# Attention behind the last scan of a Mamba-and-MoE-attention kernel: two sets of buffers, three token tiles under way, and its modulation on VectorE

## The diff under test

`alone` gets other offsets: TensorE's queue now runs S(i+2), FOa(i), PV(i+1), FO(i), OT(i+1), PT(i+2) and so on. `room` gives, in the epilogue, two sets of buffers taken in turn, which lie in hst, dtb and dub, the scan's buffers; there mixed rows have their own transposed buffer, apart from probT. Waits for the tile before become waits for the tile two before, and tile 0 waits until the last scan has been read. In the epilogue the modulation l_h is taken out of GpSimd's work and put ahead of l_lg in VectorE's. On GpSimd FO(i) and M(i+1) have the same key, 7i + 16.5, and the longer name goes first.

```diff
-    order = {"S": -4, "E": -3, "PT": 0, "PV": 3, "M": 4, "OT": 5, "FOa": 6, "FO": 6}
+    order = {"S": 0, "E": 4, "PT": 5.5, "PV": 8, "M": 9.5, "OT": 12, "FOa": 14.5, "FO": 16.5}
     rest = [p for p in pieces if p[0] not in order]
...
         }
+    at = next(i for i, p in enumerate(rows["DVE"]["epilogue"][0]) if p[0] == "l_lg")
+    rows["DVE"]["epilogue"][0][at:at] = [p for p in rows["POOL"]["epilogue"][0] if p[0] == "l_h"]
     home, turn = {}, 0
...
+        heads = (prob, probT, mixed, probT, attn[:], mxs[:], rsum[:])
+        tails = []
+        for n in range(2):
+            v0, v1, v2 = [v[:, n].rearrange("p j t -> p (j t)") for v in (hst, dtb, dub)]
+            tails.append((v0[:, 0:L], v0[:, L:2 * L].rearrange("p (k t) -> p k t", k=NT),
+                          v1[:, 0:L].rearrange("p (k c) -> p k c", k=NT),
+                          v1[:, L:2 * L].rearrange("p (k t) -> p k t", k=NT),
+                          v2[:, 0:HD], v2[:, HD:HD + 4], v2[:, HD + 4:HD + 6]))
+        def room(seg, i):
+            return (1, *heads) if seg != "epilogue" else (2, *tails[i % 2])
         hT = [ctx.enter_context(nc.psum_tensor(f"hT{i}", [P, 512], F32)) for i in range(HRING)]
...
         WEIGHTS = []
+        def modulate(eng, b, i, mod, s_mid, s_end):
+            v = bufh[:, 2 * i:2 * i + 2, :]
+            eng.tensor_tensor(v, v, mod[:, 1:2, :].broadcast_to([P, 2, D]), ALU.mult).then_inc(s_mid, 1)
+            eng.wait_ge(s_mid, done(b, 4, i))
+            eng.tensor_tensor(v, v, mod[:, 0:1, :].broadcast_to([P, 2, D]), ALU.add).then_inc(s_end, 1)
...
             def PT(b, s, i, bk, tn, seg):
+                _, prob, *_r = room(seg, i)
                 take(tn)
...
             def PV(b, s, i, bk, tn, seg):
+                _, _p, probT, *_r = room(seg, i)
                 take(tn)
...
             def OT(b, s, i, bk, tn, seg):
+                _, _p, _t, mixed, *_r = room(seg, i)
                 take(tn)
...
             def FOa(b, s, i, bk, tn, seg):
+                mixT = room(seg, i)[4]
                 take(tn)
...
                 for k in range(NT // 2):
-                    pe.matmul(bk[0][:, 0:D], probT[:, k, :], wo[:, k, :], start=(k == 0), stop=False)
+                    pe.matmul(bk[0][:, 0:D], mixT[:, k, :], wo[:, k, :], start=(k == 0), stop=False)
             def FO(b, s, i, bk, tn, seg):
+                mixT = room(seg, i)[4]
                 for k in range(NT // 2, NT):
-                    mm = pe.matmul(bk[0][:, 0:D], probT[:, k, :], wo[:, k, :], start=False, stop=(k == NT - 1))
+                    mm = pe.matmul(bk[0][:, 0:D], mixT[:, k, :], wo[:, k, :], start=False, stop=(k == NT - 1))
                 mm.then_inc(pe_["FO"], 1)
...
             def E(b, s, i, bk, tn, seg):
+                n, prob, _t, _m, _x, _a, mxs, rsum = room(seg, i)
                 act.wait_ge(tk_["S"], done(b, 8, i))
-                if i:
-                    act.wait_ge(s_ri, done(b, 8, i - 1))
+                if i >= n:
+                    act.wait_ge(s_ri, done(b, 8, i - n))
                 v = prob[:, 0:(i + 1) * P]
...
             def PT(b, s, i, bk, tn, seg):
+                _, _p, probT, *_r = room(seg, i)
                 act.wait_ge(pe_["PT"], done(b, 8, i))
...
             def OT(b, s, i, bk, tn, seg):
+                mixT = room(seg, i)[4]
                 act.wait_ge(pe_["OT"], done(b, 8, i))
                 for h in range(2):
-                    ins = act.activation(probT[:, 4 * h:4 * h + 4, :], bk[h][:].rearrange("p (k t) -> p k t", k=4),
+                    ins = act.activation(mixT[:, 4 * h:4 * h + 4, :], bk[h][:].rearrange("p (k t) -> p k t", k=4),
                                          ACT.Copy)
...
-            def modulate(b, i, mod, s_mid, s_end):
-                v = bufh[:, 2 * i:2 * i + 2, :]
-                pool.tensor_tensor(v, v, mod[:, 1:2, :].broadcast_to([P, 2, D]), ALU.mult).then_inc(s_mid, 1)
-                pool.wait_ge(s_mid, done(b, 4, i))
-                pool.tensor_tensor(v, v, mod[:, 0:1, :].broadcast_to([P, 2, D]), ALU.add).then_inc(s_end, 1)
-
             def p_h(b, s, i, *_):
...
                 pool.wait_ge(s_modp, 16 * (b + 1))
-                modulate(b, i, modp, s_ph1, s_ph)
+                modulate(pool, b, i, modp, s_ph1, s_ph)
...
-            def l_h(b, s, i, *_):
+            def l_h(b, s, i, bk, tn, seg):
+                if seg == "epilogue":
+                    return
                 pool.wait_ge(s_ln, done(b, 2, i // 2))
                 pool.wait_ge(s_modl, 16 * (b + 1))
-                modulate(b, i, modl, s_lh1, s_lh)
+                modulate(pool, b, i, modl, s_lh1, s_lh)
...
-            def M(b, s, i, *_):
+            def M(b, s, i, bk, tn, seg):
+                n, _p, _t, mixed, _x, attn, *_r = room(seg, i)
                 pool.wait_ge(tk_["PV"], done(b, 8, i))
-                if i:
-                    pool.wait_ge(pe_["OT"], done(b, 8, i - 1))
+                if i >= n:
+                    pool.wait_ge(pe_["OT"], done(b, 8, i - n))
                 w = rw[:, i, :].rearrange("p (k e) -> p k e", k=NT)
                 pool.tensor_tensor(mixed.rearrange("p k (e d) -> p k e d", e=2),
-                                   attn[:].unsqueeze(1).unsqueeze(1).broadcast_to([P, NT, 2, HD]),
+                                   attn.unsqueeze(1).unsqueeze(1).broadcast_to([P, NT, 2, HD]),
                                    w.unsqueeze(3).broadcast_to([P, NT, 2, HD]), ALU.mult).then_inc(s_mix, 1)
...
+            def l_h(b, s, i, bk, tn, seg):
+                if seg == "epilogue":
+                    dve.wait_ge(s_ln, done(b, 2, i // 2))
+                    dve.wait_ge(s_modl, 16 * (b + 1))
+                    modulate(dve, b, i, modl, s_lh1, s_lh)
             def l_lg(b, s, _k, bk, tn, seg):
...
             def S(b, s, i, bk, tn, seg):
+                n, prob, _t, _m, _x, _a, mxs, _r = room(seg, i)
                 dve.wait_ge(pe_["S"], done(b, 8, i))
-                if i:
-                    dve.wait_ge(pe_["PT"], done(b, 8, i - 1))
+                if i >= n:
+                    dve.wait_ge(pe_["PT"], done(b, 8, i - n))
+                elif seg == "epilogue":
+                    dve.wait_ge(s_turn, B * SLOTS)
                 if i == 0:
...
                 dve.wait_ge(s_s, done(b, 16, 2 * i + 1))
-                if i:
-                    dve.wait_ge(s_exp, done(b, 8, i - 1))
+                if i >= n:
+                    dve.wait_ge(s_exp, done(b, 8, i - n))
                 dve.tensor_scalar(mxs[:, 3:4], mxs[:, 2:3], -(HD ** -0.5), None, ALU.mult).then_inc(tk_["S"], 1)
...
             def PV(b, s, i, bk, tn, seg):
+                n, _p, _t, _m, _x, attn, _mx, rsum = room(seg, i)
                 dve.wait_ge(s_exp, done(b, 8, i))
...
                 dve.wait_ge(pe_["PV"], done(b, 8, i))
-                if i:
-                    dve.wait_ge(s_mix, done(b, 8, i - 1))
-                dve.tensor_scalar(attn[:], bk[0][:, 0:HD], rsum[:, 1:2], None, ALU.mult).then_inc(tk_["PV"], 1)
+                if i >= n:
+                    dve.wait_ge(s_mix, done(b, 8, i - n))
+                dve.tensor_scalar(attn, bk[0][:, 0:HD], rsum[:, 1:2], None, ALU.mult).then_inc(tk_["PV"], 1)
...
                        "l_st": l_st,
-                       "l_lg": l_lg, "l_gt": l_gt, "q": q, "S": S, "PV": PV, "FO": FO},
+                       "l_h": l_h, "l_lg": l_lg, "l_gt": l_gt, "q": q, "S": S, "PV": PV, "FO": FO},
                  core, lambda: [read_out(B - 1, q) for q in range(SLOTS - READ, SLOTS) if q % J in FWD])
```

## The program it belongs to

```python
x = x + ga * mamba_both_ways(layernorm(x) * (1 + ca) + sa)       # the scans
h = layernorm(x) * (1 + cb) + sb                                  # l_n, then the modulation l_h
rw = gating(h, sim_matrix, gates)                                 # l_lg, l_gt: weights of 16 experts per token
q, k, v = (einsum('bte,bted->btd', rw, einsum('btc,ecd->bted', h, w)) for w in (q_proj, k_proj, v_proj))
scores = where(causal, einsum('bqd,bkd->bqk', q, k) / 8, -inf)    # S
attn = einsum('bqk,bkd->bqd', softmax(scores), v)                 # E, PT, PV
mixed = attn[:, :, None, :] * rw[..., None]                       # M
x = x + gb * einsum('bted,edc->btc', mixed, o_proj)               # OT, FOa, FO
```

## Baseline

| | before |
|---|---|
| median of 3 runs | 4877.92 us (4876.69 to 4884.95) |
| the profiled execution | 4878.47 us |
| its span | 4875.9 us |
| TensorE busy | 4251.6 us (87%) |
| VectorE busy | 4193.7 us (86%) |
| GpSimd busy | 3538.0 us (73%) |
| ScalarE busy | 2956.9 us (61%) |
| last residual of the last scan on GpSimd ends | 4639.7 |
| modulation of the last batch, on GpSimd | 4648.07 to 4658.38 |
| expert products q on TensorE | 4667.4 to 4753.1 |
| attention of the last batch, first S to last FO add | 4756.9 to 4873.7 |

### One profiled run, no edit

The page is one execution under the profiler, slowest core; times in us unless marked ns, Lnnn a source line. Parts: engine busy times, 40 slices in busy tenths (PEclk is TensorE's granted clock), DMA queues, the critical chain, the costliest instruction groups (busy, mean ns, idle before and its releaser), DMA issues. The chain is left out here.

```text
span 4875.9 us, 72553 instructions
## 1 busy us (share of the span) xinstructions
PE 4251.6 (87%) x22704; PEld 3132.3 (64%) x22704; DVE 4193.7 (86%) x5936; ACT 2956.9 (61%) x5136; POOL 3538.0 (73%) x2993
## 2 busy tenths in 40 slices
PE   4777788998899888998889988999889988899786
PEld 1455456775677656776567756776567765677585
DVE  1888899988999889998899889998899988998941
ACT  3666665667655676566755676556765666656501
POOL 3767877688766897768876788678976688767611
PEclk7888899999999999999999999999999999999887
DMA  2111111111111111111111111111111111111100
GB/s 68 39 38 43 47 51 51 48 52 56 51 45 53 57 47 46 51 51 51 47 53 50 48 48 60 45 55 54 51 42 50 51 53 52 51 49 49 42 29 18
DMA packets 149157, 236.35 MB, mean 48 GB/s; under 512 B 19592, under 2 KB 70792, under 8 KB 147376
## 3 DMA queue, kind: packets, MB, share of 16 engines
q1 hardware_dynamic: 148784, 231.72, 15.2%
HBM read 205.40 MB, written 26.26 MB: 48 GB/s over the span
## 5 line engine op out<-in xcount | busy, mean ns | idle before, releaser
L1438 POOL TENSOR_TENSOR binp<-dub,brow 128x512 f32<-128x512 f32 x2048 | 2576.0, 1275 | 842.5 <-DVE hst L1660 689.1
L1289 ACT ACTIVATE dec<-dtb,aneg 128x512 f32<-128x512 f32 x2048 | 1398.3, 689 | 981.6 <-DVE hst L1660 973.9
L1067 PE MATMUL hT<-ident,hst 128*128 128x128 f32 x8192 | 1282.2, 286 | 355.0 <-DVE acc L1640 312.0
L1067 PEld LDWEIGHTS hT<-ident,hst 128*128 128x128 f32 x8192 | 983.2, 146 | 834.1 <-DVE hst L1660 451.6
L1660 DVE TENSOR_TENSOR_SCAN hst<-dec,carry,binp 128x512 f32<-128x512 f32 x1024 | 1288.1, 1271 | 151.4 <-ACT dec L1289 91.1
L1660 DVE TENSOR_TENSOR_SCAN hst<-dec,binp 128x512 f32<-128x512 f32 x1024 | 1225.9, 1210 | 178.3 <-ACT dec L1289 71.7
L1640 DVE SCALAR_TENSOR_TENSOR acc<-hT,ct,acc 128x512 f32<-128x512 f32 x1536 | 1115.5, 726 | 61.4 <-PE hT L1067 56.9
L1005 PE MATMUL side<-wexp,h2T 128*128 128x192 f32 x3800 | 709.1, 332 | 17.1 <-DVE bufh L1591 13.6
L1005 PEld LDWEIGHTS side<-wexp,h2T 128*128 128x128 f32 x3800 | 622.3, 193 | 51.6 <-DVE bufh L1591 27.8
L894 PE MATMUL side<-upad,cdiag 128*128 128x512 f32 x1024 | 478.5, 597 | 4.1 <-issue 3.1
L1269 ACT ACTIVATE wgt<-hT,ct 128x512 f32<-128x512 f32 x512 | 345.2, 674 | 23.6 <-PE hT L1067 23.1
(11 more groups left out here) (219 smaller groups left out, 4809.7 us busy)
## 6 DMA issues: line engine op xcount, KB each, us to landing
brow<-b_scratch SPq DMA_DIRECT2D x512, 256.0 KB, 3.2
wexp<-in_wqkv SPq DMA_DIRECT2D x64, 384.0 KB, 4.2
hyt<-partial_scratch SPq DMA_DIRECT2D x128, 128.0 KB, 2.9
bufx<-in_x SPq DMA_DIRECT2D x8, 1024.0 KB, 5.7
partial_scratch<-bufx SPq DMA_DIRECT2D x8, 1024.0 KB, 5.8
partial_scratch<-hyt SPq DMA_DIRECT2D x64, 128.0 KB, 1.8
wexp<-in_wo SPq DMA_DIRECT2D x8, 1024.0 KB, 5.9
out<-ft SPq DMA_DIRECT2D x64, 128.0 KB, 1.8
```

Source lines behind the costliest of these rows:

```text
L1067: mm = pe.transpose(hT[hbank(q)][:, j * P:(j + 1) * P], hst[:, i % 2, j, t * P:(t + 1) * P], ident[:])
L1289: act.activation(dec[r % DRING][:], dtb[:, s % 2, j, :], ACT.Exp, scale=aneg[s // 2][:, j, n:n + 1]).then_inc(s_dec, 1)
L1438: pool.tensor_tensor(binp[:, r % RING, :], dub[:, s % 2, j, :], brow[:, i % BROWS, :], ALU.mult)\
```

## On the chip

About level: a run takes 0.37% less time than it did.

| | before | after |
|---|---|---|
| median | 4880.62 us (4876.69 to 4884.95, 5 runs) | 4860.39 us (4856.67 to 4865.59, 5 runs) |
| ratio, 95% interval | | 0.9963 (0.9950 to 0.9976) |
| the profiled execution, its span | 4878.47, 4875.9 us | 4858.48, 4856.7 us |
| last residual of the last scan ends | 4639.7 | 4636.8 |
| first product of the modulation to the gate's first matmul | 12.3 us | 7.4 us |

The ratio is 18 us less (12 to 24), and the kernel is faster by 0.37%. Between the two traces the span is 19.2 us shorter: 4.9 us in the modulation, 0.6 us in the gate and the expert products, 10.9 us in the attention, and 2.8 us ahead of all of them, where the scans run the same instructions in both kernels.

What follows compares the result with a forecast made beforehand. The change acts only behind the last scan, about 236 us, where modulation and attention set the end. Savings of 5 (modulation), 5.5 (attention waits) and 3 (clock) sum to 13.5 us, giving 4865 us, range 4857 to 4871.

Steps and rivals of the forecast that it cites:

- Modulation: Behind the last scan, four pairs of GpSimd operations move to VectorE, a pair about 1.4 us instead of 2.57: 5 us less.
- Waits in the attention: TensorE's idle time over seven tiles falls from 28.8 to 23.9 us, 5 less, plus 0.5 at the start; 3.2 us a tile stays.
- The clock: In the attention, one long wait a tile instead of three leaves one slow stretch over OT, PT, S: 3 us less, uncertain by 5.
- The way to the other side: In the attention, 3.2 us waits keep TensorE at 1.2 GHz; S and PT double, about 16 us more; FO slow throughout: 4885 us.

Runs made afterwards that it cites:

- run 5: Not a label: in "a run 5 us above the median" the 5 counts microseconds; the run is the profiled execution of the unchanged kernel before, 4878.47 us.

## Afterwards

### Why the prediction was right in its sum and wrong in one step

The prediction was 4865 us, range 4857 to 4871; the kernel took 4860.39 us. What made it faster, as far as the traces and runs show it: moving the modulation of the last batch from GpSimd to VectorE took 4.9 us off the path, and the new order of the attention pieces, with its buffers, took 4.9 us off TensorE's idle time there (35.2 to 30.3 us). Each came back in every trace of a kernel that had it. On top the clock returned 6 us in one trace of the changed kernel and 1 us in another. The two sure parts were forecast by their cause and nearly to size. That the total fell inside a range of 14 us is in part luck: 10.4 us of the gain are accounted for in both traces of the changed kernel, 13.5 were forecast, two series of runs gave 18 and 16, and the kernel before alone spread over 22 us (4863.77 to 4885.38).

- **Modulation, forecast 5 us less.** Measured 4.9: from the first product to the gate's first matmul 12.3 us before, 7.4 us after, and 12.3 us again with only the modulation put back on GpSimd. A product of 128x512 took 1.26 us on GpSimd and 0.69 us on VectorE, 1.8 times. The Trainium skill, "GPSIMD Engine Reference", section "3.1 Elementwise — side-by-side cycle accounting", gives 1.96 times for an addition over rows of 2048 f32; the trace agrees in kind, at 1.8 for rows of 512.

- **Waits in the attention, forecast 5.5 us less, with one of 3.2 us a tile left.** Measured 4.9 us less, with 3.27 us left ahead of each OT, the transposes of the mixed rows M. In tiles 1 to 7 the waits fell from 28.8 to 24.1 us, where 23.9 were forecast, and in tile 0 by 0.3 us, where 0.5 were forecast. The forecast named the cause: on GpSimd M(i+1), whose input was ready, sorted behind the addition of FO(i), which cannot start before TensorE has ended FO(i) and VectorE has scaled it. The order had removed TensorE's waits for ScalarE's two copies (21.2 us to 1.2 us, of which 4.5 us had been the next tile's exponential standing ahead of the copy) and given back most of it here (11.2 us to 26.2 us). With M moved ahead of that addition, and nothing else, the wait fell to 0.72 us for seven tiles, the attention from 105.9 to 75.6 us (17.5 us of idle time and 12.8 us that the clock returned), and the ratio to the kernel before from 0.9963 to 0.9902 (0.9885 to 0.9918).

- **Which part of the change saves the waits.** The order, not the second set of buffers. The forecast spoke of the order alone and did not say so outright. With both sets and the old order the attention took 115.8 us with 34.4 us of idle time; with the new order and one set TensorE's idle time was 30.2 us, as with two, and the kernel took 4857.82 us where the changed kernel took 4859.88 us beside it. That single set still had a buffer of its own for the transposed mixed rows; the order without it was not run. No wait of TensorE in the new order ends on a buffer of the tile before.

- **The clock, forecast 3 us less, uncertain by 5, from a single slow stretch a tile over OT, PT and S. This is the step that missed.** The stretch did not lie there. OT often ran at the upper level of 2.4 GHz behind its wait (1.1 us in tiles 1 to 3 of the first trace, against 1.9 us in tile 0), and the lower level of 1.2 GHz came behind it, on the score products and on FOa, the first half of the output projection: FOa still took 3.5 to 3.8 us in four of eight tiles in the first trace of the changed kernel (2.0 us at the upper level), and 3.8 us in four of eight, though not the same ones, in the second. For the same 324 matmuls TensorE was busy for 81.7 and 81.5 us in two traces with the old order and for 75.7, 80.8, 81.9 and 84.5 us in four with the new one (the changed kernel twice, with the modulation back on GpSimd, with one set of buffers). The mean of the four, 80.7, is 0.9 us less than that of the two; a size of 3 us cannot be called shown, nor can the 6 us of the first pair of traces. What is shown is the clock's whole cost: with 22 further transposes a tile in the waits, which no result needs, the granted clock was 0.98, the 324 matmuls took about 59 us, and the kernel took 4841.90 us, ratio 0.9936 (0.9922 to 0.9951), though TensorE did 21 us of work more. So in the two traces of the changed kernel the low clock cost 17 and 22 us of the attention. The Trainium skill, "TensorE: Matmul & The Clock Gate", section "Part 1: The HAM clock gate (the "warmup" mystery)", says that one kernel shows a different number of slow matmuls at its start from run to run. In the two traces of the changed kernel the same holds of a stretch at its end, 75.7 and 80.8 us.

- **The way to the other side, a slower kernel, forecast as 4885 us.** It needed TensorE at 1.2 GHz all through the attention. Its number was too low for what it named: the score products and the transposes of the probabilities doubled add 16 us to a kernel 10.5 us shorter, which gives 4883, and FO, the second half of the output projection, slow in all tiles (3.75 us each in place of 18.9 us in all) adds 11 more. The granted clock was 0.75 to 0.82 in the four traces of the new order, so it did not come. Still, with one set of buffers TensorE was busy for 2.8 us longer than in the kernel before, at 0.75, and the attention was shorter only by its waits.

- **What the sum did not hold.** 4.9 and 4.9 us, and 0.6 us in the expert products, are 10.4 us; the first series of runs gave 18 us (12 to 24), the second 16 us (10 to 21). The clock's 6 us of the first trace bring 16.4. From the end of the last scan to the end of the span, where alone the change acts, the kernel before took 236.2 us and the changed kernel 219.9 and 224.6 us in its two traces, 16.4 and 11.7 us less; with the modulation back on GpSimd it was 4.4 us less, with the old order 6.9 and with one set of buffers 7.8. The rest of each trace's gain lies ahead of the change: the last residual of the last scan, of which every instruction is the same in all kernels, ended at 4639.7 in the kernel before and between 4628.4 and 4638.1 in the seven other traces. A spread of 10 us there is as large as the sure part of the gain. With the modulation put back on GpSimd the ratio was 0.9995 (0.9985 to 1.0004), where the sure 4.9 us of waits would give 0.9990: the two agree within the interval. But the changed kernel is 14 to 16 us below that one, and the modulation explains 4.9 of them; the clock's part between these two was 6.2 us by one trace and 1.1 by another, and where the remainder comes from stays open. Whether anything but chance moves the end of the scans was not tested either; of the kernel before there is one trace, and it came from a run 5 us above the median of the runs taken later.

### What to carry to other kernels

When several tiles are put under way, look at each engine's own queue for a piece that is ready but stands behind one that waits for the end of the tile before: here a tie in a sort key cost 30 us of 4860, more than the whole change gained. Before doubling buffers, look whether any wait names one of them; here the new order with a single set, in which only the transposed mixed rows had a buffer of their own, was as fast. The kernel before had the same pattern on ScalarE, where a copy that was ready stood behind an exponential that was not. And where TensorE waits again and again, count what the clock costs as a term of its own, from rows at either level, and do not put a precise number on what a rearrangement returns of it.

### What the runs showed of the hardware

Where the lower level fell changed between executions: with the same instructions and the same eight waits of 3.3 us, FOa of tile 0 took 3.62 us in one trace and 1.99 us in another, that of tile 5 1.99 and 3.78 us. The granted clock of the attention was 0.82 and 0.77. That 176 extra transposes make a kernel faster was expected; they do so by 13 to 15 us (ratios 0.9936 against 0.9963 and 0.9967). In the changed kernel the eight waits of 3.3 us cost 26 us in standing still, and the slower matmuls that go with them another 17 to 22 us. Where the same wait was 0.72 us, with M moved ahead, FOa took 2.0 us in all seven tiles behind it.
